# Twelve sorted passes over four experts in place of eight experts for every tile: a graph-attention and mixture-of-experts kernel on one core

## The chip, the cores and the metric

The kernel runs on one core of one Trainium2 chip. The metric is the device time of one execution in microseconds (us), and less is better. The core has five engines that run their own instruction streams and meet at semaphores: PE (matrix products), DVE (VectorE), ACT (ScalarE), POOL (GpSimd) and SP (SyncE, which here only issues DMAs).

## The reference, cut to what matters

The input is 1354 tokens of 256 features and a 1354 by 1354 adjacency matrix. A graph-attention layer comes first, then a feed-forward layer with a shared part and routed experts. Each token picks one of two groups by `argmax`, and two of the four experts of that group:

```python
x = x + gnn(layernorm(x), adj, W, a, wtrans)       # attention over the neighbours, twice (e and -e)
flat = layernorm(layernorm(x)) * ln_scale + ln_bias
out_shared = swiglu(flat @ shared_in_w.T) @ shared_out_w.T + shared_out_b
g_idx = argmax(flat @ group_gate_w.T + group_bias)           # G = 2 groups
e_sel = (flat @ expert_gate_w.T).reshape(S, 2, 4)[:, g_idx] + expert_bias[g_idx]
topv, topi = top_k(softmax(e_sel), 2)                        # 2 of 4 experts
topv = topv / (topv.sum() + 1e-8)
h_expert = swiglu(flat @ expert_in_w.T)                      # one hidden layer of 512 for all experts
routed = cnt @ expert_out_bias
for e in range(8):
    routed = routed + comb[:, e:e+1] * (h_expert @ expert_out_weight[e].T)
x = x + out_shared + routed
```

The hidden layer of the experts is shared; only the second product, 512 to 256, differs by expert. `comb` is zero for the six experts that a token did not pick.

## The kernel before, in words

The 1354 tokens are cut into T = 11 tiles of R = 124 rows (the last has 114). Products that need more than 16 bits of precision are made from a high and a low f16 part: `hi*hi`, `hi*lo` and `lo*hi`.

The start (about 50 us) loads and splits weights and makes what the attention needs. Then the work is a software pipeline: `tile(t, more)` does the attention of tile t and the feed-forward of tile f = t - 1, and `last_tile()` does the feed-forward of tile 10. Tile 1 stands apart (the last weights come in there), tiles 2 to 9 are a loop on each engine, tile 10 and `last_tile` follow it. The order of every engine is written out by hand, and each engine works strictly through its list.

In one `tile(t)` the steps that matter are these.

- `shifts(t, u)` on PE makes attention logits for a third (a unit u) of the columns; `scores` on DVE (L893) adds a ramp; `exps` and `highs` on ACT (L620, L625) take the exponential and its f16 part; `lows` on POOL (L512) makes the low part; `attend(t, u)` on PE (L1217, L1218, L1222) multiplies with the values.
- `tail_start`, `tail_middle`, `tail_end` on DVE (L901 to L929) normalise the result of tile t, with an exponential on ACT (`elu_part`, L633) and a power on POOL (`rstd`, L496) between. The last step writes `y` (L929), from which the next tile's `flat_transposes` (L1230) start. So `y` closes the ring from tile to tile.
- `flat_part` on ACT (L640, L643) and `flat_low` on POOL (L516) give the input of the feed-forward. `hidden(f, 0)` and `hidden(f, 1)` on PE (L1258) are the first layers of the shared part and of the experts. `tanhs` (ACT, L647), `swiglu` (DVE, L982 and L986), `hid_high` (ACT, L653) and `hid_low` (POOL, L521) turn them into the f16 pair `h_hi`, `h_lo`.
- `gate_start`, `gate`, `gate_end` on DVE (L938 to L973) make `comb`. `mask` on ACT (L562, L564) and two long reductions on DVE (`prepare_max`, L866) prepare the next tile's adjacency row; `ramps` (ACT, L615, eleven of them) and `mrow_copy` (L629) follow.
- `expert_pair(f, p)` on PE (L1294, L1295, L1298) multiplies the hidden layer with the weights of two experts: twelve matmuls of 512 columns into one bank. `add_pair` on DVE (L1010, L1013) adds the bank's two halves to `acc_o`, each times its column of `comb`. There are four pairs for every tile. Three of them stand at the end of `tile(t)`, the fourth at the start of the next. `shared_out` (L1275 to L1280) and `add_shared` (L992) are the shared part's second layer.
- `store(t)` on SP sends `acc_o` to `out` with two plain DMAs.

Of the kernel before, what the change touches and what calls it, by code (L numbers as in the profile page):

```python
# [19 lines left out]
P = 128  # L20
F32 = mybir.dt.float32
F16 = mybir.dt.float16
BF16 = mybir.dt.bfloat16
ALU = mybir.AluOpType
# [18 lines left out]
GATE_STEPS = 10  # L43


def gnn_moe_kernel(nc, x, adj, gat_w, gat_a, wtrans, ln_pair, sh_in, sh_out, sh_out_b,
# [19 lines left out]
    PAIR_BANK = [0, 2, 3, 1]  # L66


    END_ORDER = [0, 1, 3, 2], [0, 3, 2, 1]
    NPAIR = E // 2  # L70
# [5 lines left out]
    NORM_PARTS = [(0, 2), (2, 6), (6, 8), (8, T)]  # L76
    assert C == 256 and KH == 4 and E == 8 and T == 11 and LAST > 64 and 112 < LAST_R <= R

    with ExitStack() as ctx:
# [51 lines left out]
        tail_sb = sb("tail_sb", [P, 4, C])  # L131
        new, elu, x1, y = (tail_sb[:, n, :] for n in range(4))
# [21 lines left out]
        h_hi = sb("h_hi", [P, 2, KH, P], F16)  # L154
        h_lo = sb("h_lo", [P, 2, KH, P], F16)
        acc_o = sb("acc_o", [P, C])

        stage = sb("stage", [P, STAGES, 1024])
        words = [0]
# [10 lines left out]
        wt_lo = sb("wt_lo", [P, 2 * KC, C], F16)  # L170
        gw_sb = early(KC * C).rearrange("p (k c) -> p k c", c=C)
# [115 lines left out]
        comb_ready = sem("comb_ready")  # L287
        half_added = sem("half_added")
        pair_mm = sem("pair_mm")
        pair_used = sem("pair_used")  # L290
        out_stored = sem("out_stored")
# [30 lines left out]
        def t_is_end(t):  # L322

            return isinstance(t, int) and t == T - 1
# [48 lines left out]
        def _(sp):  # L373
# [40 lines left out]
            def store(t):  # L414

                if t_is_end(t):
                    sp.wait_ge(so_used, T)
                    for a, b in LAST_PARTS:
                        sp.dma_start(out[t * R + a:t * R + b, :], acc_o[a:b, :]).then_inc(out_stored, 16)
                else:  # L420
                    sp.wait_ge(pair_used, NPAIR * (t + 1))
                    for a, b in ROW_PARTS:
                        dst = out[t * R + a:t * R + b, :] if isinstance(t, int) else out[bass.ds(t * R + a, b - a), :]
                        sp.dma_start(dst, acc_o[a:b, :]).then_inc(out_stored, 16)

# [1011 lines left out]
```

## Time and profile before

| | |
|---|---|
| median of 3 runs | 374.19 us (373.9 to 375.12) |
| the profiled execution's own time | 375.38 us |
| its span, first to last instruction | 373.5 us |
| mean granted clock of PE | 0.973 |
| PE busy | 331.6 us, 89% |
| DVE busy | 303.6 us, 81% |
| ACT busy | 209.0 us, 56% |
| POOL busy | 158.9 us, 43% |

The profiled execution took 1.9 us more than its span, and 1.2 us more than the median. A busy PE is counted from the start of a matmul to its modelled end, and matmuls overlap, so what a matmul costs in a dense stretch is read from the distance between two starts.

### The profile page before, as it was taken

The numbers are of one execution on the slowest core, as the hardware profiler recorded it, in microseconds if no ns is written. First come the engines' busy times: TensorE is split into PE (matmuls) and PEld (weight loads), VectorE is DVE, ScalarE is ACT, GpSimd is POOL, SyncE is SP. The second block draws the span as 40 slices with busy tenths as digits, with TensorE's granted clock in tenths as the row PEclk, the third lists the DMA queues.
The fourth block names the chain that finished last, engine by engine and source line by source line (L and its number), as shares of the span: only waits on it lengthen the run. The fifth ranks groups of instructions, "written<-read, shape, count | busy, mean of one in ns | idle before, by whom it ended". The sixth has DMA issues, their size and how long they took to land.

```text
span 373.5 us, 8223 instructions
## 1 busy us (share of the span) xinstructions
PE 331.6 (89%) x2940; PEld 234.7 (63%) x2940; DVE 303.6 (81%) x761; ACT 209.0 (56%) x395; POOL 158.9 (43%) x142
## 2 busy tenths in 40 slices
PE   1696497688789999999999999999999999999997
PEld 0362246277349758758668668578578588487563
DVE  4868965897997779979989989989989877876564
ACT  2688389377427737637638547456466368362120
POOL 7199828352425514515425435335245155053120
PEclk9999699689899999999999999999999999999999
DMA  7979400053000201102002002002002000000000
GB/s 224 306 218 271 162 1 0 2 170 88 1 0 17 72 1 26 59 0 68 17 9 76 1 14 72 0 14 72 0 14 66 0 14 0 0 18 1 2 14 14
DMA packets 10367, 19.63 MB, mean 53 GB/s; under 512 B 1969, under 2 KB 7329, under 8 KB 10350
## 3 DMA queue, kind: packets, MB, share of 16 engines
q1 hardware_dynamic: 10344, 19.40, 18.2%
q8 instruction: 10, 0.16, 0.2%
q14 instruction: 7, 0.06, 0.0%
q10 hardware_dynamic: 6, 0.01, 0.0%
HBM read 18.01 MB, written 1.39 MB: 52 GB/s over the span
## 4 chain that ended last, share of the span: by engine, by line
PE 54%; DVE 23%; issue 11%; ACT 6%; DMA 4%; POOL 1%; SPq 1%; DVEq 0%; ACTq 0%
PE psum L1298 10%; PE psum L1294 9%; PE psum L1295 9%; DVE work L893 5%; PE psum L1258 4%; PE psum L1222 4%; PE psum L1217 4%; PE psum L1218 4%; DVE cmp_gt L957 3%; DMA stage<-ex_out 2%; PE psum L1205 2%; DMA work<-gat_a 2%; PE psum L1188 2%; DVE gact L982 1%; PE psum L1275 1%
## 5 line engine op out<-in xcount | busy, mean ns | idle before, releaser
L512 POOL TENSOR_TENSOR work<-work 128x992 f16<-128x992 f32 (+3 forms) x33 | 68.7, 2084 | 42.0 <-ACT work L625 42.0
L1294 PE MATMUL psum<-ew,h_hi 128*128 128x512 f16 x176 | 67.6, 384 | 2.7 <-ACT h_hi L653 2.7
L1295 PE MATMUL psum<-ew,h_hi 128*128 128x512 f16 x176 | 67.7, 385 | 0.0
L1258 PE MATMUL psum<-flat_hi,in_hi 128*128 128x124 f16 (+1 forms) x352 | 59.6, 220 | 0.6 <-POOL flat_lo L516 0.6
L1258 PE MATMUL psum<-flat_hi,in_lo 128*128 128x124 f16 (+1 forms) x352 | 59.6, 220 | 0.0
L1258 PE MATMUL psum<-flat_lo,in_hi 128*128 128x124 f16 (+1 forms) x352 | 59.6, 220 | 0.0
L1217 PE MATMUL psum<-v_hi,work 128*128 128x257 f16 x242 | 54.8, 273 | 0.0
L1218 PE MATMUL psum<-v_lo,work 128*128 128x256 f16 x242 | 54.8, 273 | 0.0
L521 POOL TENSOR_TENSOR h_lo<-hid,h_hi 128x496 f16<-128x496 f32 (+1 forms) x22 | 31.4, 1429 | 52.4 <-ACT h_hi L653 52.4
L1298 PE MATMUL psum<-ew,h_lo 128*128 128x512 f16 x176 | 45.3, 380 | 0.0
L866 DVE CUSTOM_DVE_ANT_0 ttr_out<-madj,t_row 128x1354 bf16<-128x1354 bf16 x22 | 37.3, 1694 | 6.3 <-issue 6.3
L893 DVE TENSOR_TENSOR work<-psum,ramp 128x496 f32<-128x496 f32 (+3 forms) x66 | 38.1, 619 | 2.4 <-issue 1.3
L620 ACT ACTIVATE work<-work 128x992 f32<-128x992 f32 (+3 forms) x33 | 31.4, 950 | 13.8 <-DVE work L893 13.7
L1010 DVE SCALAR_TENSOR_TENSOR acc_o<-psum,comb,acc_o 128x256 f32<-128x256 f32 x43 | 20.8, 484 | 20.5 <-PE psum L1298 19.2
L615 ACT ACTIVATE ramp<-s_row,t_ramp 128x124 f32 (+1 forms) x121 | 36.2, 383 | 1.7 <-DVE t_ramp L839 1.7
L1258 PEld LDWEIGHTS psum<-flat_hi,in_hi 128*128 128x128 f16 x352 | 35.7, 102 | 0.8 <-POOL flat_lo L516 0.6
L640 ACT ACTIVATE flat<-psum,lnsb 128x128 f32<-128x128 f32 x22 | 8.9, 454 | 48.9 <-PE psum L1230 48.9
L1258 PEld LDWEIGHTS psum<-flat_lo,in_hi 128*128 128x128 f16 x352 | 35.0, 99 | 0.2
L1258 PEld LDWEIGHTS psum<-flat_hi,in_lo 128*128 128x128 f16 x352 | 35.0, 100 | 0.0
L625 ACT ACTIVATE work<-work 128x992 f16<-128x992 f32 (+3 forms) x33 | 31.5, 955 | 3.0
L1222 PE MATMUL psum<-v_hi,work 128*128 128x257 f16 x242 | 32.0, 272 | 0.0
L496 POOL TENSOR_TENSOR mv<-mv,neg_half 128x1 f32<-128x1 f32 x11 | 6.1, 551 | 59.9 <-DVE mv L923 59.9
(186 smaller groups left out, 706.0 us busy)
## 6 DMA issues: line engine op xcount, KB each, us to landing
adj_sb<-adj SPq DMA_DIRECT2D x11, 592.4 KB
stage<-ex_out SPq DMA_DIRECT2D x8, 512.0 KB, 5.9
out<-acc_o SPq DMA_DIRECT2D x11, 112.0 KB
xall<-x SPq DMA_DIRECT2D x1, 1120.0 KB
xall<-x SPq DMA_DIRECT2D x2, 512.0 KB, 4.9
stage<-sh_in SPq DMA_DIRECT2D x2, 512.0 KB, 10.3
stage<-ex_in SPq DMA_DIRECT2D x2, 512.0 KB, 11.2
adj_sb<-adj SPq DMA_DIRECT2D x10, 63.5 KB
```

What stands on the lines that cost most here:

```text
L512: nc.gpsimd.tensor_tensor(scored(p_lo[:, u], t, u), scored(prob[:, u % 2], t, u), scored(p_hi[:, u], t, u), ALU.subtract).then_inc(plo_don ...
L615: nc.scalar.activation(ramp[:, j, 0:r], s_row[:, i], ACT.Relu, bias=t_ramp[:, j:j + 1], scale=1.0 - SLOPE).then_inc(ramp_ready, 1)
L625: nc.scalar.activation(scored(p_hi[:, u], t, u), scored(prob[:, u % 2], t, u), ACT.Copy).then_inc(phi_done, 1)
L866: prep.link(nc.vector.tensor_tensor_reduce(out=ttr_out[:, :], in0=madj[:, 0:N], in1=t_row[:, 0:N], scale=1.0, scalar=-2 * BIG, op0=(ALU.ad ...
L893: nc.vector.tensor_tensor(o3, q3, ramp[:, j0:j0 + n, 0:rows(t)], ALU.subtract if s else ALU.add).then_inc(z_done, 1)
L1217: mm(acc_ps[s][:, 0:VW], lhsT=p_hi[:, u, s, i], rhs=v_hi[:, j0 + j, s, 0:VW], start=(j0 + j == 0), stop=False)
L1218: mm(acc_ps[s][:, 0:C], lhsT=p_hi[:, u, s, i], rhs=v_lo[:, j0 + j, s, :], start=False, stop=False)
L1222: ins = mm(acc_ps[s][:, 0:VW], lhsT=p_lo[:, u, s, j * P:(j + 1) * P], rhs=v_hi[:, j0 + j, s, 0:VW], start=False, stop=(j0 + j == T - 1))
L1258: ins = mm(bank[:, c * P:c * P + rows(t)], lhsT=a[:, w, k, cols], rhs=b[:, k, 0:rows(t)], start=(n == 0), stop=(n == len(terms) - 1))
L1294: mm(bank, lhsT=h_hi[:, 1, k, :], rhs=ew[:, 0, k, cols], start=(k == 0), stop=False)
L1295: mm(bank, lhsT=h_hi[:, 1, k, :], rhs=ew[:, 1, k, cols], start=False, stop=False)
L1298: ins = mm(bank, lhsT=h_lo[:, 1, k, :], rhs=ew[:, 0, k, cols], start=False, stop=(k == KH - 1))
```

## The change

The experts' second layer is taken out of the tile. Each token's row (the expert hidden layer as f16 high and low parts, the sum so far, its four weights and its token number: 776 words) is written to a table `slots` in device memory, at a place that depends on its group: group 0 from the front, group 1 from the back. Rows are then read back in twelve passes of 128 consecutive slots; a pass takes only the four experts (two pairs) of one group, and its finished rows are scattered to `out`. A count of how many tokens of each group there are so far decides which group a pass takes and where it starts.

- PE: `expert_pair` runs twice for a pass in place of four times for a tile, with weight columns that are known only at run time (a register loaded by `pass_group`). `pass_transposes` turns the rows of a pass (eight transposes); `slot_counts` counts tokens with two small matmuls. `hidden_expert` has rows of tokens as its output: 12 matmuls of 512 columns in place of 48 of 124.
- DVE: two `add_pair` for a pass; `slots_from` is new; the last scaling of `comb` is gone from it.
- ACT: `pass_copy` copies 1024 f16 values of each partition out of PSUM for a pass.
- POOL: `group_of`, `row_keys_of`, `slots_of`, `choose` are new small operations; `store_rows` and `store_out` are indirect DMAs that POOL issues.
- SP: `sorted_rows` loads a number from `ctrl` and issues the load of 128 rows; the plain stores to `out` are gone.

Pass p runs LEAD = 4 tiles behind: passes 0 to 6 inside tiles 4 to 10, passes 7 to 11 in `last_tile`. The hardware loops are written out on all engines.

```diff
-    PAIR_BANK = [0, 2, 3, 1]
-    END_ORDER = [0, 1, 3, 2], [0, 3, 2, 1]
-    NPAIR = E // 2
+    PASSES = T + 1
+    LEAD = 4
+    LOOP_PASSES = T - LEAD
+    ROWS_BUF = 4
+        def pass_after(p):
+            return min(p + 2, T - 1)
...
+            def sorted_rows(p):
...
+                sp.wait_ge(pass_ctrl, p + 1)
+                sp.wait_ge(rows_out, 16 * (pass_after(p) + 1))
+                after(sp, out_stored[p % ROWS_BUF], 16 * (p // ROWS_BUF))
+                first = sp.value_load(ctrl[0:1, p, 0:1], min_val=0, max_val=SLOTS - P)
+                sp.dma_start(srow[p % ROWS_BUF], slots[bass.ds(first, P), :]).then_inc(rows_in[p % ROWS_BUF], 16)
...
+            def store_rows(t):
+                pool.wait_ge(slot_cast, t + 1)
+                pool.wait_ge(row_keys, t + 1)
+                pool.wait_ge(hlo_done[1], t + 1)
+                pool.wait_ge(so_used, t + 1)
+                pl.indirect_dma_start(slots, bass.IndirectOffsetOnAxis(ap=slot_u[0:rows(t), 0:1], axis=0),
+                                      tok_row[0:rows(t), :], None).then_inc(rows_out, 16)
...
             def tile(t):
                 f = t - 1
                 flat_low(f)
                 lows(t, 0)
                 lows(t, 1)
+                group_of(f)
                 hid_low(f, 0)
+                if t > LEAD:
+                    store_out(t - LEAD - 1)
                 lows(t, 2)
                 hid_low(f, 1)
-                if isinstance(t, int) and t == 1:
+                row_keys_of(f)
+                slots_of(f)
+                if f >= 2:
+                    choose(f - 2)
+                if t == 1:
                     weight_split(BY_POOL[-1])
                 rstd(t)
+                store_rows(f)
...
+            def pass_copy(p):
+                act.wait_ge(ht_tr, p + 1)
+                after(act, pair_mm, PAIRS * (p - 1))
+                nc.scalar.activation(ht[p % 2].rearrange("p a b -> p (a b)"), h_bank(p).bitcast(F16), ACT.Copy).then_inc(ht_done, 1)
...
                 if more:
                     ramps(t + 1)
+                if t >= LEAD:
+                    pass_copy(t - LEAD)
+                if more:
                     mrow_copy(t + 1)
                 elu_part(t)
...
+                slots_from(f)
+                tail_start(t)
                 add_shared(f)
-                tail_start(t)
-                add_pair(f, 0)
                 tail_middle(t)
-                add_pair(f, 1)
                 tail_end(t)
-                add_pair(f, *((END_ORDER[0][2], 2) if t_is_end(t) else (2,)))
+                if t >= LEAD:
+                    add_pair(t - LEAD, 0)
...
             def last_tile():
 
                 f = T - 1
                 flat_transposes(f)
-                expert_pair(f - 1, END_ORDER[0][3])
-                hidden(f, 1, first=True)
-                hidden(f, 0)
-                pe.wait_ge(acc_used, T)
-                gate_logits(f, last_logit_ps)
-                first, second, *others = END_ORDER[1]
-                expert_pair(f, first)
-                expert_pair(f, second)
+                expert_pair(T - LEAD - 1, 1, group_col[T - LEAD - 1])
+                gate_logits(f)
+                hidden_shared(f)
+                slot_counts(f)
+                hidden_expert(f)
+                pass_transposes(LOOP_PASSES)
                 counts(f)
-                for p in others:
-                    expert_pair(f, p)
                 shared_out(f)
+                for p in range(LOOP_PASSES, PASSES):
+                    if p > LOOP_PASSES:
+                        pass_transposes(p)
+                    col = pass_group(p)
+                    expert_pair(p, 0, col)
+                    expert_pair(p, 1, col)
```

How the order on an engine moves is seen best in its rows. A row is a line of the kernel, the operation, what it writes and reads, its shape, how often it stands there in a run, and in brackets the semaphores that it waits for.

PE, before, the last pairs of the program, in `last_tile` (ew are the expert weights, h_hi and h_lo the hidden layer):

```order
L1264 MATMUL psum<-ident_h,cnt 128x128 [waits hid_shared,cnt_ready]
L1294 MATMUL psum<-ew,h_hi 128x512 [waits hid_shared,hhi_expert]
L1295 MATMUL psum<-ew,h_hi 128x512
...
L1298 MATMUL psum<-ew,h_lo 128x512 [waits hlo_expert]
L1298 MATMUL psum<-ew,h_lo 128x512 x3
L1294 MATMUL psum<-ew,h_hi 128x512 [waits cnt_copied,hhi_expert]
L1295 MATMUL psum<-ew,h_hi 128x512
...
L1275 MATMUL psum<-so_hi,h_hi 128x256 [waits pair_used,cnt_copied,hhi_shared]
```

PE, of the change, the seam between pass 7 and pass 8 in `last_tile` (stage holds the rows of a pass, wt_hi and wt_lo now hold its turned hidden layer, ctrl the group):

```order
L1537 MATMUL psum<-ew,wt_lo 128x512
L1538 MATMUL psum<-ew,wt_lo 128x512
L1512 MATMUL psum<-ident_h,stage 128x128 [waits z_done,rows_in0]
L1512 MATMUL psum<-ident_h,stage 128x128 x7
L1518 TENSOR_LOAD ctrl [waits pass_ctrl]
L1518 ISA x2
L1536 ISA [waits ht_done,pair_used,hid_expert]
L1536 MATMUL psum<-ew,wt_hi 128x512
L1537 ISA
L1537 MATMUL psum<-ew,wt_hi 128x512
L1538 MATMUL psum<-ew,wt_hi 128x512
```

Before, pair followed pair and waited for nothing but its bank. Now each of the passes 8 to 11 starts with transposes that wait for its rows, and its first pair stands behind them and waits for ACT's copy. `ISA` rows are register operations of PE's sequencer.

POOL, before, the whole of tile 10:

```order
L516 TENSOR_TENSOR flat_lo<-flat,flat_hi 128x256 [waits flat_h]
L512 TENSOR_TENSOR work<-work 128x8x114 [waits phi_done] x2
L521 TENSOR_TENSOR h_lo<-hid,h_hi 128x4x124 [waits hhi_shared]
L512 TENSOR_TENSOR work<-work 128x2x3x114 [waits phi_done]
L521 TENSOR_TENSOR h_lo<-hid,h_hi 128x4x124 [waits hhi_expert]
L496 TENSOR_TENSOR mv<-mv,neg_half 128x1 [waits stats1]
```

POOL, of the change, the second half of tile 5, from the shared part's low half to the store of rows (L577 is `lows`, L589 the experts' low half, L561 the power):

```order
L587 TENSOR_TENSOR h_lo<-hid,h_hi 128x4x124 [waits hhi_shared,group_chain]
L676 TENSOR_SCALAR key_f<-stage,turn 128x1 [waits pass_ctrl,rows_in0]
L678 CAST key_u<-key_f 128x1 [waits key_chain]
L681 DMA out<-stage,key_u 1354x256 [waits pair_used,key_chain]
L577 TENSOR_TENSOR work<-work 128x2x3x124 [waits phi_done]
L589 TENSOR_TENSOR tok_row<-hid,tok_row 128x512 [waits hhi_expert]
...
L643 CAST slot_u<-slot 128x1 [waits slot_done]
L651 TENSOR_TENSOR reach<-moved,slot 128x1 [waits slot_done]
...
L656 TENSOR_SCALAR ctrl<-base_f 128x1
L561 TENSOR_TENSOR mv<-mv,neg_half 128x1 [waits stats1]
L665 DMA slots<-tok_row,slot_u 1590x776 [waits hlo_expert,so_used,row_keys,slot_cast]
```

POOL's list of a tile grows from seven instructions to twenty-six. The scatter to `out` now stands ahead of the third `lows`, and eleven small operations stand between the experts' low half and the power that `y` waits for.

## Rows read from the trace of the kernel before

**Rows 1.** The page: the span, and busy time of each engine.
```profile
span 373.5 us, 8223 instructions
PE 331.6 (89%) x2940; PEld 234.7 (63%) x2940; DVE 303.6 (81%) x761; ACT 209.0 (56%) x395; POOL 158.9 (43%) x142
```

**Rows 2.** Windows, tile by tile: length, busy us and instructions of each engine, clock, DMA.
```profile
76.50:103.50 27.00, 21.68 (x198) 17.26 (x199) 24.01 (x45) 16.20 (x30) 13.08 (x9) 0.87 0.31 90
211.21:238.15 26.94, 26.32 (x245) 19.43 (x243) 24.00 (x63) 16.13 (x32) 10.63 (x7) 1.00 0.10 30
318.79:344.85 26.06, 26.06 (x244) 19.40 (x243) 19.38 (x53) 10.01 (x18) 8.84 (x7) 1.00 0.02 7
```

**Rows 3.** Timeline of PE, first matmul of two successive pairs: start, duration, instruction.
```profile
212.02 0.38 PE L1294 MATMUL psum<-ew,h_hi 128*128 128x512 f16 x1
...
214.61 0.38 PE L1294 MATMUL psum<-ew,h_hi 128*128 128x512 f16 x1
```

**Rows 4.** Timeline of DVE, a tile of the loop from the end of `y`.
```profile
216.43 0.40 DVE L929 TENSOR_SCALAR tail_sb<-tail_sb,mv 128x256 f32<-128x256 f32 x1
217.41 0.48 DVE L1010 SCALAR_TENSOR_TENSOR acc_o<-psum,comb,acc_o 128x256 f32<-128x256 f32 x1 [0.57 <-PE psum L1298]
218.62 1.26 DVE L893 TENSOR_TENSOR work<-psum,ramp 128x496 f32<-128x496 f32 x2 [0.21 <-issue]
220.64 0.48 DVE L1010 SCALAR_TENSOR_TENSOR acc_o<-psum,comb,acc_o 128x256 f32<-128x256 f32 x1 [0.76 <-PE psum L1298]
...
225.16 2.08 DVE L957 TENSOR_TENSOR cmp_gt<-cmp_gt,cmp_eq 128x64 f32<-128x64 f32 x1
230.61 0.90 DVE L973 TENSOR_SCALAR comb<-comb,route 128x8 f32<-128x8 f32 x1
233.74 0.67 DVE L986 SCALAR_TENSOR_TENSOR hid<-psum,gact 128x496 f32<-128x496 f32 x1
237.69 0.43 DVE L992 SCALAR_TENSOR_TENSOR acc_o<-psum,tail_sb 128x256 f32<-128x256 f32 x1
```

**Rows 5.** Timeline of POOL: two `lows`, the power, a small operation.
```profile
225.09 2.08 POOL L512 TENSOR_TENSOR work<-work 128x992 f16<-128x992 f32 x1 [0.84 <-ACT work L625]
232.00 2.45 POOL L512 TENSOR_TENSOR work<-work 128x744 f16<-128x744 f32 x1 [0.52 <-ACT work L625]
215.63 0.55 POOL L496 TENSOR_TENSOR mv<-mv,neg_half 128x1 f32<-128x1 f32 x1 [5.68 <-DVE mv L923]
17.86 0.23 POOL L490 TENSOR_SCALAR rs<-mv 128x3 f32<-128x3 f32 x1 [1.88 <-DVE mv L783]
```

**Rows 6.** Timeline of ACT, the same tile.
```profile
221.06 1.03 ACT L625 ACTIVATE work<-work 128x992 f16<-128x992 f32 x1
228.35 1.43 ACT L564 ACTIVATE madj<-madj,minus_big 124x1354 bf16<-124x1354 bf16 x1
234.53 0.62 ACT L653 ACTIVATE h_hi<-hid 128x496 f16<-128x496 f32 x1 [1.97 <-DVE hid L986]
235.05 3.27 ACT L615 ACTIVATE ramp<-s_row,t_ramp 128x124 f32 x11
```

**Rows 7.** Timelines of the end: `y` of tile 10, the last sum, the last store.
```profile
349.33 0.40 DVE L929 TENSOR_SCALAR tail_sb<-tail_sb,mv 128x256 f32<-128x256 f32 x1
370.79 0.42 DVE L1064 SCALAR_TENSOR_TENSOR acc_o<-psum,acc_o 128x256 f32<-128x256 f32 x1 [0.35 <-PE psum L1280]
371.24 0.65 SPq L419 DMA_DIRECT2D out<-acc_o x2
```

**Rows 8.** DMA issues on the page: KB each, median us from issue to landing.
```profile
stage<-ex_out SPq DMA_DIRECT2D x8, 512.0 KB, 5.9
xall<-x SPq DMA_DIRECT2D x1, 256.0 KB, 2.9
```

**Rows 9.** Windows of 3 us around a pause of PE (columns as in rows 2).
```profile
63.00:66.00 3.00, 0.00 (x0) 0.00 (x0) 2.92 (x6) 2.68 (x10) 2.92 (x2) 1.00 0.00 0
...
69.00:72.00 3.00, 2.58 (x9) 1.27 (x10) 2.59 (x9) 2.89 (x5) 0.00 (x0) 0.50 0.02 5
```

More of the change, by code:

```diff
@@ L130, in gnn_moe_kernel @@
                       for h in range(2))
[L131 to L132 removed]
+        tail_sb = sb("tail_sb", [P, 5, C])
+        new, elu, y = (tail_sb[:, n, :] for n in range(3))
+        x1s = [tail_sb[:, 3 + n, :] for n in range(2)]
         bn = sb("bn", [P, 6])
@@ L442, in _ @@
+            for p in range(LOOP_PASSES, PASSES):
+                sorted_rows(p)
+            for n in range(ROWS_BUF):
+                sp.wait_ge(out_stored[n], 16 * len(range(n, PASSES, ROWS_BUF)))
         @block.gpsimd
@@ L546, in _ @@
             rstd(0)
-            tile(1)
-            with pool.Fori(2, T - 1) as t:
+            sort_start()
+            for t in range(1, T):
                 tile(t)
-            tile(T - 1)
-            flat_low(T - 1)
-            hid_low(T - 1, 1)
-            hid_low(T - 1, 0)
+            last_tile()
         @block.scalar
@@ L712, in last_tile @@
                 flat_part(f)
+                route_exp(f)
+                tanhs(f, 0)
+                hid_high(f, 0)
                 tanhs(f, 1)
                 hid_high(f, 1)
-                tanhs(f, 0)
-                hid_high(f, 0)
-                route_exp(f)
                 cnt_copy(f)
+                for p in range(LOOP_PASSES, PASSES):
+                    pass_copy(p)
             v_high(0)
@@ L752, in _ @@
             tile(1, True)
-            with act.Fori(2, T - 1) as t:
-                tile(t, True)
-            tile(T - 1, False)
+            for t in range(2, T):
+                tile(t, t < T - 1)
             last_tile()
@@ L1113, in _ @@
                                            op0=ALU.mult, op1=ALU.subtract).then_inc(bias_done, 1)
-            tile(1, True)
-            with dve.Fori(2, T - 2) as t:
-                tile(t, True)
-            tile(T - 2, True)
-            tile(T - 1, False)
+            for t in range(1, T):
+                tile(t, t < T - 1)
             last_tile()
@@ L1393, in _ @@
             mrow_part(1)
-            tile(1, True)
-            with pe.Fori(2, T - 1) as t:
-                tile(t, True)
-            tile(T - 1, False)
+            for t in range(1, T):
+                tile(t, t < T - 1)
             last_tile()
```

453 lines of the change are left out of this document (314 added, 139 removed).

## The prediction

> **What bounds the kernel now.** I read the page first, then windows cut at the tiles' edges, then the timelines of PE, DVE, POOL and ACT over one tile, and last the end. The page gives a span of 373.5 us with PE busy 89% [rows 1]. The windows say where: a tile of the loop takes 26.94 us and PE is busy in 26.32 of them at full clock, DVE in 24.00; POOL (10.6) and ACT (16.1) have room [rows 2]. So PE bounds the nine tiles from 2 to 10, and DVE is close behind. After `y` of tile 10 ends at 349.7 there are 23.8 us left, 21.5 of them to the last sum [rows 7].
>
> One pair costs PE 2.59 us (214.61 - 212.02), twelve matmuls at 0.216 [rows 3]. Four pairs are 10.4 of a tile's 26.9. That is the prize. All 44 pairs are 114 us; the change runs 24, so PE gives up 20 times 2.59 = 52 us and gets some 6 back (transposes).
>
> **What the change does to a tile with a pass (4 to 9).** PE: -5.2 for two pairs, +0.5 for eight transposes of 128 columns (at the 0.055 us of a 124 to 128 column matmul, a quarter of 0.216), +0.1 for counting. 26.9 becomes 22.3. The experts' first layer stays (48 matmuls of 124 columns, or 12 of 512: the same columns). PE's register load and register operations have no row in this trace; I bound them by 0 and 1 us a pass, and take 0 in the loop, where PE waits at that place anyway (the paragraph on ACT).
>
> So the ring from `y` to `y` decides, and it runs through DVE. In the loop it has two halves [rows 4]. From the end of `y` (216.83) to the end of the second `swiglu` (234.41) are 17.6 us. In it stand a wait of 0.57 for a pair (gone: pass pair 0 is ready by then), 0.21 of issue, a wait of 0.76 for the other pair (it stays, at about 1.0: PE still has transposes and 2.59 between `y` and that pair's end), and the last product of the gate, 0.90 (gone). 17.6 - 0.57 - 0.21 - 0.90 + 0.25 = 16.2. From there to the next `y` are 26.93 - 17.6 = 9.35. Two `add_pair` of 1.04 stand in it; removing them saves 2.1, but they covered the waits for ACT's exponential and POOL's power (0.55 and its semaphores, [rows 5]), of which 0.75 comes back, and `add_shared` (0.43) now covers the other. With 0.2 for `slots_from` and 0.2 for seams I get 9.35 - 2.1 + 0.75 + 0.4 = 8.4. Sum 24.6.
>
> ACT gets `pass_copy`: 1024 elements, and 992 take 1.03 [rows 6], so 1.05. It stands behind `ramps`. From the end of `swiglu`: `hid_high` 0.1 + 0.6, `ramps` 3.3, copy 1.05, so 5.0; `new` for the exponential is ready after 3.55 + 1.8 = 5.3. Just covered. PE's first pair of the pass waits for it too: it starts at 5.1 after `swiglu` and ends at 7.7, before `y` at 8.4. PE idles some 2 us there, and that hides the register load.
>
> POOL is the engine to fear. Small operations cost 0.23 and a semaphore seam of 0.08 [rows 5]. Seventeen of them are 5 us; the indirect DMAs have no row. SP's issue of two plain ones takes 0.65 [rows 7], the longest POOL instruction of a tile 2.45 [rows 5]; I bound one by 0.3 and 3.0 us and take 1.2, nearer to the issue since only a list of rows has to be made. POOL goes from 10.6 to 18 us a tile: not full, but it is a queue. The scatter to `out` stands before the third `lows`: that low part is needed by `attend` about 19 us after `y`, and POOL gets there at 18.5 to 19.2. Then come the experts' low half (1.3), four keys (1.0), the slot cast (0.3) and `choose` (1.8): 23.5 to 24, where the power is wanted at 23.4. I add 0.4: **25.0 a tile**. Six tiles: -11.6 us.
>
> There is one more row to weigh. DVE's L957 compares 64 elements and takes 2.08 us in the loop; it starts 0.07 after a POOL product and ends with it, and a POOL product of 744 elements takes 2.45 where one of 992 takes 2.08 [rows 4, 5]. The two engines block each other. By the Trainium skill (SBUF — State Buffer, the reading of its diagram) the shared port pair goes to whoever starts first, for the whole instruction; the trace agrees. The same page warns that a DMA issued from GpSimd is starved while DVE holds the pair ("The 'DVE blocks DMA' trap"). That speaks against this change, and is a rival below. More POOL work also means more such blocks; the 0.4 holds what I expect of them.
>
> **Tiles without a pass.** Tile 1 is held by late weights and DVE's splitting of them, not by pairs. Its tail loses one `add_pair` of 1.04 ahead of `y`, and the first scores of tile 2 no longer wait for pairs. POOL's preparations (memsets and masks, some 3 us) fit ahead of its first `flat_low`. I take -1.5 (bounds -3, +2). Tiles 2 and 3: PE falls to 17 us and DVE to 21. But the ring goes on through ACT, whose list between `y` and the second `swiglu` adds up to 13 us (the two long exponential pairs 4.1, four times 1.03, `mask` 2.8, its second half 1.43 [rows 6], behind the shifts, the third pair 1.7, the rest), then 8.4 as above: 22.7. PE now pauses for 5 to 6 us before each `y`, and after such a pause the granted clock is 0.50 [rows 9], the 1.2 GHz level, so the next first layer takes up to 2.6 more. I take 24.5: -2.4 each, **-4.9** (bounds 21 and 27 a tile). Tile 10 has no preparation; PE bounds it at 26.06 with DVE at 19.4 [rows 2], and without two pairs it takes 22.5: **-3.5**.
>
> **The end.** Here the change gives back. Before, four pairs of tile 10 and one of tile 9 lay behind `y`(10). Now five passes of two pairs do, and they are chained. Counted from the end of `y`(10):
> - first layers done at 9.5 (transposes 0.5, pair 2.6, logits 0.6, twice 2.6, seams). The experts' `swiglu` ends at 11.8, ACT's high half at 12.6, `cnt_copy` at 12.9, `shared_out` (13 matmuls) at 14.4, `add_shared` at 14.9.
> - POOL has the keys and the slot at 15.4 and issues the store of 114 rows (354 KB). Issue 1.2, landing by the loads of 256 and 512 KB, 2.9 and 5.9 us [rows 8], about 3.5: 20.
> - SP loads its number and issues the load of pass 8 (397 KB), 4.5 us: 24.5. Meanwhile PE has done pass 7 by 19.6 and pauses 5 us.
> - passes 8 to 11 each take 0.5 (transposes) + 1.25 (ACT's copy and two seams) + 5.2 = 6.95, since the transposes of the next pass stand behind the pairs of this one: 27.8, so 52.3. The pause drops PE to the lower clock for part of pass 8 [rows 9]: +1.8.
> - `add_pair` 1.1, the scatter's issue 1.2 and landing 2.1: **58.5**, against 23.8: **+34.7** (bounds 52 and 64).
>
> By the Trainium skill (DMA: Bandwidth & Descriptors, Anatomy of one DMA) a DMA from GpSimd takes about 2.0 us plus its bytes at 436 GB/s. An estimate by that page for the 354 KB store is 2.8 us, issue in, against my 4.7, and the end would come to 56.6; no row here has such a DMA.
>
> **The sum.** 373.5 - 1.5 - 4.9 - 11.6 - 3.5 + 34.7 = 386.7 us of span, +13.2. The profiled execution took 375.38, so 388.6 for one like it; the median of the runs lies 1.2 below it, 374.19 + 13.2 = **387.4**. I say 387.
>
> **The rivals.**
> - *Deeper loop, faster (0.16).* The ring does not hold at DVE's 24.6, since DVE's 4 us of blocks (L957, L973 and two others) shrink when they meet POOL elsewhere, and a tile falls to PE's 22.3. Six tiles give 27.8, tiles 2 and 3 give 8, tile 10 gives 4, and with a short end of 54 (+30): 373.5 - 1.5 - 39.8 + 30.2 = 362. For it: PE's work is really gone. Against it: DVE loses only 3 of its 24 busy us. The point that decides: with the end at +34.7 and the other tiles as above, six tiles must give 24.8, a tile below 22.8.
> - *POOL becomes the bound (0.15).* An indirect issue takes 3 us, or DVE starves it. Then `lows` is 1.8 late, the power 3 late, and a tile with a pass takes 27.5: +3.4 in place of -11.6, and the five issues and landings of the end add 4: 406. For it: POOL's list quadruples and is in series with `y`. Against it: its sum is 18 us.
> - *PE's registers cost (0.06).* Sixteen register operations for a pass, at 0.1 each in the open, 1.6 us for each of twelve passes, 19 us at most: 395 to 405. Against it: a 512-column matmul gives the sequencer 0.216 us to run ahead in.
> - *The round trip is late in the loop too (0.03).* A pass's rows must land within 16 us of `y`; store and load need about 10.
>
> **How the numbers follow.** A difference of under 0.3% (1.1 us) can't be told from none. My case, 0.57, has its own range 378 to 397. Faster cases hold 0.16, no change 0.03, slower ones 0.81. For 8 in 10 the range must take in most of the POOL and register cases and the mild half of the faster one: 369 to 403.
>
> **What would show each step.** `y` to `y` near 25 in tiles 4 to 9 and 24.5 in 2 and 3; PE busy down by some 46 us; POOL near 18 us a tile, with the power waiting for POOL's own queue; PE idle about 5 us once after pass 7 and 1.2 to 1.3 before each later pass; 58 us from the last `y` to the end. I am wrong if an indirect issue takes much more or less than 1.2 us, if DVE's blocks change by over 1 us a tile, or if PE's matmuls with a register in the address come further apart than 0.216.

## The result: 10% slower, outside the range of the prediction

| | before | changed |
|---|---|---|
| median, first comparison | 374.65 us (4 runs, 373.9 to 376.29) | 413.46 us (4 runs, 412.88 to 416.16) |
| profiled span | 373.5 us | 411.3 us |
| PE, POOL busy | 331.6, 158.9 us | 315.1, 241.5 us |
| `y` of tile 10 ends at | 349.7 us | 346.8 us |
| from there to the end | 23.8 us | 64.5 us |

The ratio is 1.104 (95% interval 1.101 to 1.108). I had predicted 387, with 369 to 403 as the range. Slower was right, the size was not.

The changed kernel's page, where [rows 1] stood for before:

```profile
span 411.3 us, 7294 instructions
PE 315.1 (77%) x2422; PEld 213.6 (52%) x2422; DVE 285.3 (69%) x721; ACT 219.7 (53%) x407; POOL 241.5 (59%) x375
```

Its windows by tile, columns as in [rows 2]: tile 2, tile 8, tile 10, the end. (The expectation of choose_late calls this tile 8 "tile 7".)

```profile
108.10:135.35 27.25, 21.07 (x161) 16.38 (x161) 21.17 (x54) 15.93 (x31) 14.52 (x18) 0.81 0.14 39
...
269.34:296.30 26.96, 23.05 (x201) 16.41 (x198) 20.96 (x58) 16.95 (x32) 17.31 (x26) 1.00 0.21 58
323.90:346.80 22.90, 21.96 (x195) 16.09 (x192) 15.39 (x48) 10.78 (x18) 15.70 (x27) 1.00 0.15 42
346.80:411.30 64.50, 43.26 (x254) 22.42 (x254) 17.34 (x47) 9.26 (x15) 22.71 (x56) 0.90 0.17 52
```

In tile 8 the busiest engine works 23.05 of 26.96 us; before, PE worked 26.32 of 26.94 [rows 2]. PE gave up its work, and the tile did not get shorter. When no engine is full, the waits are what to read. Two stand out in the changed kernel (columns: who waits, for whom, us in total, times, the longest).

```profile
PE psum L1494 <- DVE slot L1202: 17.3, 9, 5.5
PE psum L1422 <- POOL work L577: 13.4, 8, 2.3
```

The first is `shared_out`, which waits for `slot_done`, the result of DVE's `slots_from`; and that stands on DVE behind both swiglus and `prepare_shift`. The second is `attend`, which waits for the third `lows`. POOL in tile 8 shows why that one is late:

```profile
286.48 1.09 POOL L681 DMA_INDIRECT out<-stage,key_u  x1 [0.83 <-POOL key_u L678]
287.61 1.93 POOL L577 TENSOR_TENSOR work<-work 128x744 f16<-128x744 f32 x1
...
295.29 0.58 POOL L561 TENSOR_TENSOR mv<-mv,neg_half 128x1 f32<-128x1 f32 x1 [0.88 <-DVE mv L1121]
296.53 1.44 POOL L665 DMA_INDIRECT slots<-tok_row,slot_u  x1 [0.66 <-issue]
```

The scatter's issue takes 1.09 us and sits 0.83 idle before that; the `lows` starts 18.3 after `y` (269.34), where before it started 15.2 after (232.00 - 216.83, [rows 4, 5]). The power, L561, waits for DVE and not for POOL's own queue.

At the end PE waits twice for a load of rows, 4.52 and 5.53 us:

```profile
359.94 0.62 PE L1512 MATMUL psum<-ident_h,stage 128*128 128x128 f16 x8 [4.52 <-DMA stage<-slots]
361.07 0.37 PE L1494 MATMUL psum<-so_hi,h_hi 128*128 128x256 f16 x1 [0.46 <-ACT cnt_t L853]
...
374.85 1.04 PE L1512 MATMUL psum<-ident_h,stage 128*128 128x128 f16 x8 [5.53 <-DMA stage<-slots]
```

The first one is pass 7's, and I had not seen it. Its transposes stand ahead of `shared_out`, so the last store of rows waited too. The DMA part (median us from issue to landing) says why the rows are late:

```profile
stage<-slots SPq DMA_DIRECT2D x12, 388.0 KB, 3.2
out<-stage,key_u POOLq DMA_INDIRECT x12, 2.5
slots<-tok_row,slot_u POOLq DMA_INDIRECT x11, 9.3
```

The store of rows lands after 9.3 us (5.6 for the last tile's 114 rows), the load of as many bytes after 3.2. The single DMA records show how a store is shared out. They carry two rows each, and a share with an odd number of rows closes with a record of one row. A store of 124 rows has four such closing records, each followed by a small semaphore packet, so it went in four shares of 31 rows; a store of 114 rows has six. The scatter to `out` of 128 rows closes with sixteen semaphore packets.

### The profile page after: what moved, and what is told of

The parts are those of the page before. It is cut to its first block, busy times and chain, and to the rows that moved or that the text cites. A ratio compares the mean times of both kernels' runs of the same rounds, so it can differ in the third digit from the quotient of the medians.

```text
span 411.3 us, 7294 instructions
## 1 busy us (share of the span) xinstructions
PE 315.1 (77%) x2422; PEld 213.6 (52%) x2422; DVE 285.3 (69%) x721; ACT 219.7 (53%) x407; POOL 241.5 (59%) x375
## 4 chain that ended last, share of the span: by engine, by line
PE 32%; issue 18%; POOL 17%; DVE 13%; ACT 11%; DMA 8%; SPq 1%; POOLq 0%; DVEq 0%; ACTq 0%
PE psum L1454 7%; PE psum L1536 4%; PE psum L1537 4%; PE psum L1538 4%; DMA slots<-tok_row,slot_u 4%; POOL work L577 3%; ACT madj L743 3%; POOL tok_row L589 3%; PE psum L1405 2%; DVE work L1089 2%; DMA stage<-ex_out 2%; PE psum L1422 2%; PE psum L1417 2%; PE psum L1418 2%; POOL h_lo L587 2%
## 5 line engine op out<-in xcount | busy, mean ns | idle before, releaser
L577 POOL TENSOR_TENSOR work<-work 128x992 f16<-128x992 f32 (+3 forms) x33 | 66.4, 2020 | 31.6 <-ACT work L806 31.4
L1062 DVE CUSTOM_DVE_ANT_0 ttr_out<-madj,t_row 128x1354 bf16<-128x1354 bf16 x22 | 39.0, 1774 | 11.8 <-issue 11.8
L1422 PE MATMUL psum<-v_hi,work 128*128 128x257 f16 x242 | 32.7, 276 | 13.4 <-POOL work L577 13.4
L587 POOL TENSOR_TENSOR h_lo<-hid,h_hi 128x496 f16<-128x496 f32 (+1 forms) x11 | 19.5, 1777 | 32.2 <-ACT h_hi L835 32.1
L1454 PE MATMUL psum<-flat_hi,in_hi 128*128 128x124 f16 (+1 forms) x176 | 36.2, 243 | 1.3 <-POOL flat_lo L581 1.3
L796 ACT ACTIVATE ramp<-s_row,t_ramp 128x124 f32<-128x124 f32 (+1 forms) x121 | 36.1, 382 | 1.7 <-DVE t_ramp L1035 1.7
L1454 PE MATMUL psum<-flat_lo,in_hi 128*128 128x124 f16 (+1 forms) x176 | 36.1, 243 | 0.0
L1454 PE MATMUL psum<-flat_hi,in_lo 128*128 128x124 f16 (+1 forms) x176 | 35.9, 243 | 0.0
L1422 PEld LDWEIGHTS psum<-v_hi,work 128*128 128x128 f16 x242 | 22.9, 97 | 18.7 <-POOL work L577 15.6
L681 POOL DMA_INDIRECT out<-stage,key_u x12 | 12.9, 1074 | 32.1 <-DVE stage L1215 25.4
L1494 PE MATMUL psum<-so_hi,h_hi 128*128 128x256 f16 x44 | 15.1, 358 | 17.8 <-DVE slot L1202 17.3
L1182 DVE SCALAR_TENSOR_TENSOR gact<-gact,psum 128x512 f32<-128x512 f32 (+2 forms) x22 | 14.9, 677 | 15.0 <-ACT gact L829 14.9
L1417 PEld LDWEIGHTS psum<-v_hi,work 128*128 128x128 f16 x242 | 23.6, 97 | 2.7
L1418 PEld LDWEIGHTS psum<-v_lo,work 128*128 128x128 f16 x242 | 23.6, 97 | 2.5
L1405 PE MATMUL psum<-mrow,madj 128*128 128x248 f16 (+1 forms) x121 | 19.9, 287 | 5.0 <-DVE work L1089 3.1
```

The lines of the kernel that those rows point to most:

```text
L577: nc.gpsimd.tensor_tensor(scored(p_lo[:, u], t, u), scored(prob[:, u % 2], t, u), scored(p_hi[:, u], t, u), ALU.subtract).then_inc(plo_don ...
L587: nc.gpsimd.tensor_tensor(h_lo[:, :, 0:r], by_chunk(hid, r), h_hi[:, :, 0:r], ALU.subtract).then_inc(hlo_done[w], 1)
L796: nc.scalar.activation(ramp[:, j, 0:r], s_row[:, i], ACT.Relu, bias=t_ramp[:, j:j + 1], scale=1.0 - SLOPE).then_inc(ramp_ready, 1)
L1062: prep.link(nc.vector.tensor_tensor_reduce(out=ttr_out[:, :], in0=madj[:, 0:N], in1=t_row[:, 0:N], scale=1.0, scalar=-2 * BIG, op0=(ALU.ad ...
L1405: ins = mm(q_ps[:, j, :, 0:rows(t)], lhsT=madj[:, (j0 + j) * P:(j0 + j + 1) * P], rhs=mrow[:, :, 0:rows(t)], start=True, stop=True)
L1417: mm(acc_ps[s][:, 0:VW], lhsT=p_hi[:, u, s, i], rhs=v_hi[:, j0 + j, s, 0:VW], start=(j0 + j == 0), stop=False)
```

## The experiments

I call a seam a place where one engine waits because what it needs stands late in another engine's list. My theory was that the ring from `y` to `y` is held by two seams, the `slot_done` wait and the scatter ahead of `lows`, and the end by late rows and by passes that don't overlap. The rivals were PE itself, POOL's queue ahead of the power, and the longer program. Every run has its own y-to-y times: the ends of DVE's last tail product (L1128, the old L929). "End" is from the last of them to the end of the span. These columns come from the one profiled execution of a run, the medians from all of them, and a ratio is to the kernel before as it ran in the same rounds. For small differences look at the medians first: the profiled execution of ten took 370.89 us, 1.9 less than its median, those of nine and six_shift 377.32 and 383.31, 2.7 and 2.1 more.

| run | median us | ratio to before (95%) | tiles 2, 3 | tiles 4 to 9 | end |
|---|---|---|---|---|---|
| before | 374.65 | 1 | 26.1, 27.1 | 26.2 to 26.9 | 23.8 |
| the change | 413.46 | 1.104 (1.101 to 1.108) | 27.3, 27.3 | 25.9 to 27.6 | 64.5 |
| early_slot | 408.56 | 1.091 (1.085 to 1.097) | 25.4, 24.8 | 25.9 to 28.1 | 64.4 |
| store_early | 403.42 | 1.078 (1.074 to 1.083) | 26.8, 26.9 | 24.8 to 25.8 | 63.8 |
| loop_both | 395.69 | 1.057 (1.053 to 1.061) | 25.8, 24.9 | 24.5 to 26.0 | 64.3 |
| quarter | 402.22 | 1.074 (1.071 to 1.078) | 27.3, 27.3 | 25.9 to 29.9 | 49.0 |
| choose_late | 416.74 | 1.111 (1.108 to 1.115) | 27.1, 27.2 | 26.5 to 27.9 | 64.4 |
| unrolled | 373.50 | 0.998 (0.996 to 0.999) | 25.5, 26.7 | 26.8 | 23.9 |
| end_seven | 409.01 | 1.091 (1.088 to 1.095) | 26.9, 27.2 | 25.9 to 27.5 | 60.7 |
| end_pipe | 408.15 | 1.087 (1.080 to 1.094) | 27.3, 27.3 | 25.9 to 27.6 | 60.0 |
| pad128 | 407.67 | 1.087 (1.082 to 1.092) | 27.2, 27.3 | 25.9 to 27.6 | 58.2 |
| all5 | 386.44 | 1.032 (1.029 to 1.036) | 25.4, 24.8 | 24.5 to 25.9 | 54.9 |
| all5_quarter | 382.92 | 1.021 (1.018 to 1.024) | 24.8, 25.9 | 25.0 to 26.9 | 43.1 |
| six_shift | 381.19 | 1.016 (1.011 to 1.020) | 24.7, 24.7 | 24.1 to 25.8 | 55.6 |
| six_copy | 384.42 | 1.028 (1.024 to 1.032) | 24.8, 25.8 | 24.5 to 24.9 | 53.5 |
| eight | 378.49 | 1.009 (1.006 to 1.013) | 24.8, 24.6 | 24.1 to 24.6 | 51.7 |
| nine | 374.67 | 1.001 (0.999 to 1.003) | 24.8, 24.8 | 23.4 to 24.8 | 52.7 |
| ten | 372.81 | 0.995 (0.994 to 0.997) | 23.8, 23.8 | 22.6 to 23.9 | 51.7 |

### The two seams of the loop

**early_slot** moves one line of DVE's `tile`:

```diff
                     prepare_max(0)
+                slots_from(f)
                 swiglu(f, 1)
...
-                slots_from(f)
                 tail_start(t)
```

> Of the changed kernel one thing moves: DVE's slots_from stands ahead of the experts' swiglu in place of after prepare_shift, so that PE's shared_out no longer waits for a result that DVE makes last. Main theory (the ring is held by PE waiting at shared_out for slot_done, 2.3 to 2.5 us in tiles 2 and 3, about 1 in tiles with a pass): y to y falls from 27.3 to about 25 in tiles 2 and 3 and by 0.5 to 1 in tiles 4 to 10, 404 to 408 us in all. Rival (the wait is slack, since the exponential and the power end later anyway): under 0.3 a tile, 412 to 414.

**store_early** moves POOL's scatter:

```diff
                 lows(t, 0)
+                if t > LEAD:
+                    store_out(t - LEAD - 1)
                 lows(t, 1)
...
-                if t > LEAD:
-                    store_out(t - LEAD - 1)
                 lows(t, 2)
```

> Of the changed kernel one thing moves: POOL's scatter to out (two small operations and an indirect DMA) stands between the first and second lows in place of ahead of the third. Main theory (the scatter holds up the third lows by 2.5 us, PE's attend waits 2.3 for it, and so does the ring): tiles 5 to 10 fall by 1 to 1.5 us each, 405 to 408 in all. Rival (POOL's total is what counts, or DVE's blocks only move to another instruction): under 0.3 a tile, 411 to 414. It could lose if the second lows, now 2.5 late, is waited for by attend: +1 a tile.

**loop_both** has both.

> Both moves at once: slots_from ahead of the experts' swiglu and the scatter to out ahead of the second lows. Main theory: what the two give adds up, tiles 2 and 3 near 25, tiles 5 to 10 near 25, 398 to 403 in all. Rival (they hide each other, or a third wait takes their place): no better than the better of the two.

The same two waits as above, in early_slot, store_early and loop_both:

```profile
PEld psum L1422 <- POOL work L577: 19.5, 7, 3.6
PE psum L1422 <- POOL work L577: 17.6, 7, 3.4
...
PE psum L1494 <- DVE slot L1202: 0.3, 1, 0.3
```

```profile
PE psum L1494 <- DVE slot L1202: 23.8, 9, 5.5
...
PE psum L1422 <- POOL work L577: 1.8, 3, 0.9
```

```profile
PE psum L1422 <- POOL work L577: 1.7, 3, 0.9
...
PE psum L1494 <- DVE slot L1202: 0.9, 1, 0.9
```

Each edit takes its own wait away and lets the other grow: from 13.4 to 17.6, and from 17.3 to 23.8. So early_slot won mainly in tiles 2 and 3, where no pass stands; my 0.5 to 1 us for each later tile did not come, and tile 5 even went from 26.2 to 28.1. Singly the edits gave 4.9 and 10.0 us, together 17.8, which is more than their sum. early_slot at 408.6 just missed its range, and store_early (403.4) and loop_both (395.7) came out below the 405 to 408 and the 398 to 403 that I had expected. Two seams in one ring hide each other.

### Was it PE, POOL's queue, or the longer program?

**quarter** runs `for k in range(1)` in `expert_pair` in place of `range(KH)`: three matmuls for twelve.

> The changed kernel with only the first of the four quarters of the hidden layer multiplied in every expert pair: three matmuls in place of twelve, so three quarters of the routed experts' product are left out. PE loses 1.94 us a pair, 46.7 us over the 24 pairs. Main theory (in the loop PE is no bound, the end is a chain): tiles 4 to 9 fall by under 1 us each although PE gives up 3.9 in each, the end falls by 4 times 3.9 and less, 385 to 395 in all. Rival (PE still bounds the tile, through its queue): 3 to 3.9 a tile and the end too, 370 to 375.

PE lost 3.9 us a tile, and only tiles 7 and 8 got shorter, by 0.5 and 1.0 us (tile 8 at a clock of 1.00 in both), so PE was no bound; that part held. The end fell by 15.4 us, as expected. But 402.2 lies outside what either side expected. Tiles 5 and 9 grew, from 26.2 and 27.6 to 29.9 and 28.8; without that the run would have come to some 397, still above the 385 to 395, a range that I had set too low. Tile 5, of quarter and then of the change:

```profile
188.50:218.36 29.86, 24.19 (x175) 17.99 (x175) 23.43 (x58) 17.18 (x32) 17.48 (x27) 0.77 0.19 54
188.50:214.70 26.20, 22.16 (x193) 15.89 (x193) 20.87 (x59) 16.95 (x32) 17.46 (x27) 1.00 0.21 62
```

The granted clock is 0.77 over that tile, where the change had 1.00 with all its matmuls: parts of the tile run at the lower level of 1.2 GHz. PE is busy for longer with 18 matmul rows fewer. It had paused for 2.15 us ahead of the `y` that starts this tile, where the change paused for 0.21, and from 192 to 196 us it runs at 0.50. (In tile 9 the clock was 0.82 against 0.88.)

**all5_quarter** shows the same beside all5, with 18 matmul rows fewer and a longer tile (first the line of all5, tile 8, then that of all5_quarter, tile 8):

> All five edits, and again only the first quarter of the hidden layer in every expert pair (three matmuls for twelve, so three quarters of the routed product are left out). In the kernel with all five, PE waits only 0.5 and 1.3 us in tile 8 of 24.5. Main theory now: with the seams gone PE bounds the loop again, so tiles 4 to 9 fall from 24.5 by 1 to 2.5 us, to 22 to 23.5, where ACT's and DVE's chain takes over; the end falls by some 15; 358 to 364 in all. Rival (PE is still not the bound): tiles within 0.3 of 24.5, 370 to 373.

```profile
258.81:283.32 24.51, 22.34 (x193) 16.01 (x193) 19.79 (x59) 16.95 (x32) 17.33 (x27) 1.00 0.21 64
```

```profile
263.16:289.50 26.34, 21.91 (x175) 16.90 (x175) 20.37 (x59) 17.18 (x32) 17.37 (x27) 0.82 0.19 60
```

Windows of 2 us inside that tile of all5_quarter, after `y` and ahead of the next:

```profile
265.00:267.00 2.00, 1.80 (x11) 1.48 (x11) 1.70 (x4) 1.90 (x3) 0.66 (x1) 0.50 0.34 132
267.00:269.00 2.00, 2.00 (x22) 2.00 (x20) 1.93 (x6) 1.54 (x3) 1.56 (x1) 0.50 0.38 76
...
287.00:289.00 2.00, 0.59 (x5) 0.29 (x3) 1.28 (x6) 0.00 (x0) 1.05 (x3) 0.73 0.00 0
```

PE is busy 0.59 of 2 us ahead of `y`, and behind `y` its first layers run at 0.50. At 382.9 the run missed both its ranges, 358 to 364 and 370 to 373: the end fell by 11.8 us, but tiles 5, 6, 8 and 9 grew by 1.8 to 2.4 us each, at a clock of 0.82. Taking work away from PE is no clean test of whether PE is the bound: it takes the clock with it.

**choose_late** puts the six operations of `choose` behind `rstd(t)` and `store_rows(f)`.

> Of the changed kernel one thing moves: POOL's six small operations of choose stand behind the power and the store of rows, not ahead of the power. Rival theory (POOL's queue ahead of the power is late, as my prediction allowed 0.4 a tile for): y to y falls by 1 to 2 us in tiles 4 to 9, 402 to 408 in all. Main theory (the power waits for DVE; POOL was idle 0.9 before it in tile 7): within 0.3 a tile, 412 to 414.

It is 3.3 us slower than the change, above both its ranges. The power came no sooner, since it waits for DVE. But `choose` now stands ahead of the next tile's `flat_low`, and PE's waits for that went from 1.3 to 2.9 us in all; the rest of the 3.3 is not traced. So POOL's list ahead of the power cost nothing, as the 0.88 of idle time there had said. My 0.4 for it was wrong, and so was the place where I looked for POOL's harm.

**unrolled** is the kernel before with its five hardware loops written out.

> The kernel before with its hardware loops written out on all five engines, as the change has them, and nothing else. Rival theory (part of the loss is the longer program: instructions must be fetched): tiles 2 to 9 grow by 0.5 us or more each, 378 to 385. Main theory (none of the loss comes from it): 373.5 to 375.5.

At 373.5 the longer program costs nothing, and even gives 0.25%.

### The end

**end_seven**: `pass_transposes(LOOP_PASSES)` behind `shared_out(f)`. **end_pipe**:

```diff
-                    if p > LOOP_PASSES:
+                    if p == LOOP_PASSES + 1:
                         pass_transposes(p)
                     col = pass_group(p)
                     expert_pair(p, 0, col)
+                    if LOOP_PASSES < p < PASSES - 1:
+                        pass_transposes(p + 1)
                     expert_pair(p, 1, col)
```

**pad128** stores all 128 partitions; a second edit, not shown, gives the padding rows a slot out of range, and the bounds check drops them:

```diff
-  pl.indirect_dma_start(slots, bass.IndirectOffsetOnAxis(ap=slot_u[0:rows(t), 0:1], axis=0),
-                        tok_row[0:rows(t), :], None).then_inc(rows_out, 16)
+  pl.indirect_dma_start(slots, bass.IndirectOffsetOnAxis(ap=slot_u[:, 0:1], axis=0),
+                        tok_row[:, :], None, bounds_check=SLOTS - 1, oob_is_err=False).then_inc(rows_out, 16)
```

> Only the end differs from the changed kernel: PE's transposes of pass 7 stand behind the shared part's second layer of tile 10, not ahead of it. Main theory (they wait 4.5 us for pass 7's rows, and with them the shared product, the last store of rows and passes 8 to 11): the end falls by 3.5 to 4.5 us, 409 to 410 in all. Rival (the last store waits for the keys and POOL's list anyway): under 1 us, 412.5 to 414.

> Only the end differs: from pass 9 on, a pass's transposes stand between the two pairs of the pass before it, so that ACT's copy is made while PE multiplies. Main theory (passes 9 to 11 each pay 1.9 us of transposes and of waiting for ACT's copy in the open): the end falls by 3 times 1.4 to 1.9, 408 to 410 in all. Rival (PE's pairs wait for DVE's add_pair to empty the banks instead): under 1.5 us, 412 to 414.

> POOL's indirect store of rows covers all 128 partitions in place of 124 (the four rows of padding get a slot number out of range and are not written). Theory A (a count of rows that 16 does not divide is spread over few DMA engines: the records of the 124-row store end on 4 engines, those of the 128-row scatter on 16): the landing falls from 9.3 to 3.5 to 5 us, the end by 3 to 5 us, since the load of pass 7 and the last store are both in it: 408 to 411 in all. Theory B (DVE's instructions hold up the descriptors that GpSimd makes): the landing stays within 1 us of 9.3, and the time at 412 to 414.

All three shorten the end, by 3.8, 4.5 and 6.3 us; pad128's part is above the 3 to 5 us that I had expected. Its store of rows (count, ns of the issue, shortest, median and longest, first and last start):

```profile
L666 POOL DMA_INDIRECT slots<-tok_row,slot_u x11: 1055/1117/1272, 108.7 to 362.9; - x11
...
DMA to landing us min/median/max: 3.1/3.2/3.3
```

It lands after 3.2 us in place of 9.3, for the same 124 rows written, and under the same DVE work. So it was the number of rows that the DMA covers and not DVE. pad128 adds the bounds check too, but the change's own store of 114 rows, which has none, lands after 5.6. The Trainium skill ("DMA: Bandwidth & Descriptors", section "Why a DMA increments its semaphore by 16 and not by 1") says that a DMA is spread over the largest count of engines up to 16 that divides the slowest dimension of both its sides, which makes 4 for 124 rows, 6 for 114 and 16 for 128. The four and six closing records above, and the landings of 9.3, 5.6 and 3.2 us, agree.

**all5** holds these three and the two of the loop.

> All five edits at once: slots_from early, the scatter early, pass 7's transposes behind the shared product, the transposes of passes 9 to 11 inside the pass before, and the store of rows over 128 partitions. Main theory: the parts add up, 12 us of the loop and 10 of the end, 388 to 395 in all, still above the kernel before. Rival (one serial chain remains, and they hide each other): 398 to 406.

It came to 386.4, better than the 388 to 395 expected, and is still 3.2% above the kernel before. The end fell by 9.6 us; the three edits singly sum to 14.6, since end_seven and pad128 both cut the wait for the rows of pass 7.

### What holds the tile once the seams are gone

**six_shift** is all5 with `shifts(t, 2)` ahead of `attend(t, 0)` on PE, **six_copy** is all5 with ACT's `pass_copy` ahead of the ramps. **eight** has both, and in `last_tile` ACT's `cnt_copy` ahead of the experts' high part, and POOL's keys and slots ahead of the experts' low part, with the scatter of pass 6 behind the last store.

> All five edits and one more: PE's third shifts of a tile stand ahead of the first attend. If the ring runs from PE's shifts through ACT's mask to the experts' swiglu, a tile with a pass falls from 24.5 by 0.5 to 1.5 us, 376 to 383 in all; if not, 386.

> All five edits and one more: ACT's copy of a pass stands ahead of the eleven ramps. PE's first pair waited 1.3 us for it and DVE's y did not wait for PE; so if DVE's chain holds the ring, nothing changes in the tiles but for 25.9 in two of them, 383 to 387 in all; if PE holds it, 1 to 1.3 a tile, 376 to 379.

> All five edits and three more: PE's third shifts stand ahead of the first attend, so that ACT's mask can start 1.8 us earlier; ACT's copy of a pass stands ahead of the ramps, so that PE's first pair does not wait 1.3 us for it; in the last tile ACT's copy of the counts comes before the experts' high part, and POOL's keys and slots before the experts' low part and the scatter of pass 6 behind the last store. Expected if these are the next waits on the ring: a tile with a pass at 23.0 to 23.5 in place of 24.5, the end 2 to 3 us shorter, 370 to 378 in all, about the kernel before. Rival (they are covered by other waits): 383 to 387.

six_copy takes PE's wait of 1.3 us for ACT's copy out of the loop, and its tiles stay at 24.5; only the two odd ones of 25.9 come down. So not PE but the chain of DVE and ACT holds a tile of all5. six_shift feeds this chain, PE's shifts, ACT's `mask`, the experts' swiglu, and most of its tiles go to 24.2. That is 0.3 less, where I had expected 0.5 to 1.5, though its median of 381.2 lies in the range. eight reached 378.5, just above the 370 to 378 expected, with its tiles at 24.2 and not 23.0 to 23.5. Two rows of it, of DVE and POOL, show what was left:

```profile
242.05 1.56 DVE L1062 CUSTOM_DVE_ANT_0 ttr_out<-madj,t_row 128x1354 bf16<-128x1354 bf16 x1
```

```profile
242.27 1.56 POOL L626 TENSOR_SCALAR slot_from<-seen,slot_turn,slot_low 128x1 f32<-128x1 f16 x1
```

An operation on one element of each partition, which takes 0.34 us elsewhere, takes 1.56 beside DVE's long reduction, and PE's `slot_counts` and DVE's swiglu wait behind it. **nine** makes the scatter's keys in POOL's gap ahead of the first `lows`; **ten** also moves the counting of groups (the diff is ten against eight):

```diff
+                if t > LEAD:
+                    keys_of(t - LEAD - 1)
                 lows(t, 0)
                 if t > LEAD:
-                    store_out(t - LEAD - 1)
+                    store_out(t - LEAD - 1, keys=False)
+                group_of(f)
                 lows(t, 1)
-                group_of(f)
```

> The kernel with eight edits, and POOL makes the keys of its scatter ahead of the first lows, where it waited 1.7 us, in place of right ahead of the scatter. POOL gets to the second lows 1.0 to 1.4 us earlier, and slot_from, which took 1.56 us while DVE's long reduction held it up, comes before that reduction. If that blocking holds the tile at 24.2, it falls to 23.0 to 23.8, 371 to 376 in all, which would pass the kernel before; if the blocks only move to other instructions, 377 to 379.

> As the run with the keys early, and the counting of groups on POOL stands ahead of the second lows. The same question: if POOL's place relative to DVE's reductions decides, 370 to 376; if the blocks only move, or the second lows is now late for attend, 377 to 382.

Both came out within their first range. nine's later tiles take 23.5 us, ten's 23.6, and ten also shortens tiles 2 to 4 in its profile; how much of that comes from the two executions that were profiled is open, since the medians lie only 1.9 us apart. ten, tile 7:

```profile
224.21:247.83 23.62, 22.01 (x193) 16.11 (x193) 20.41 (x59) 16.82 (x32) 17.30 (x27) 1.00 0.22 69
```

`slot_from` is back at 0.34 us there:

```profile
232.76 0.34 POOL L626 TENSOR_SCALAR slot_from<-seen,slot_turn,slot_low 128x1 f32<-128x1 f16 x1
```

```profile
235.93 2.32 DVE L1071 CUSTOM_DVE_ANT_0 ttr_out<-madj,t_row 128x1354 bf16<-128x1354 bf16 x1
```

But now DVE's reduction is the one held up, 2.32 us for 1.56. So POOL's order was worth 0.6 us a tile; how much of that is the block and how much the gap that the early keys fill, these runs don't tell apart.

In ten, `y` of tile 10 ends 32.2 us before that of the kernel before, and the end gives 27.9 of them back (51.7 for 23.8). ten takes 372.8 us and passes both kernels: 0.5% below the kernel before (0.3 to 0.6%), and 10% below the change. The kernel before with its loops written out (373.5) ran in other rounds, and the intervals of the two ratios overlap, so whether sorting pays against that one stays open.

## Why the prediction missed, step by step

The span came out at 411.3 where the sum gave 386.7: `y` of tile 10 came 18.6 us later than in my sum, and the end took 6.0 more. Of the 18.6, 11.3 are the tiles with a pass and 5.5 are tiles 2 and 3. Another 1.7 are a slip: I took 26.94 for every tile before, but tiles 2 and 9 took 26.1 and 26.2 and left less to win.

- **Tile 1** (-1.5): measured 35.1 for 36.7, right. **Tile 10** (22.5): 22.9, right.
- **Tiles 2 and 3** (24.5 each): 27.3 each. I built the ring from ACT's list and the clock, and put the new wait of `shared_out` at nothing. I should have asked what stands on DVE ahead of `slots_from`: both swiglus and `prepare_shift`. PE sits 2.54 us there in tile 2, and then runs `shared_out` at a granted clock of 0.51:

```profile
129.10:132.10 3.00, 3.00 (x15) 1.97 (x15) 1.75 (x6) 0.27 (x1) 0.41 (x2) 0.51 0.00 0
```

- **The tile with a pass** (25.0): 25.9 to 27.6, 11.3 us over six tiles. This is the step that failed by most. The same new wait is in it (2.2 us in tile 4, 1.0 in tile 8). And the scatter ahead of the third `lows` was put at nothing: I had POOL there at 18.5 to 19.2 after `y` and called that in time for an `attend` at about 19. POOL came at 18.3, but `lows` still took 1.9, PE wanted its result at 17.9, and waited 2.3. Before, that `lows` was done 17.6 after `y`. With both waits gone (loop_both) tiles 4 to 9 take 24.5 to 26.0, around my 25.0. What I charged instead, 0.4 for POOL ahead of the power, cost nothing.
- **A pass's register operations** (0 in the loop): right; matmuls with a register in the address stand 0.216 apart in dense stretches. **The indirect issue** (1.2): 1.03 to 1.6, about right, but with 0.3 to 0.8 idle before it, which I had not counted. **PE busy** was to fall by some 46 us and fell by 16.5. The mean granted clock fell from 0.973 to 0.897, and a matmul at the lower level is busy for longer; how much of the gap that fills I did not work out.
- **The end** (58.5): 64.5. The chain of passes was nearly right (6.95 each; 7.1 to 7.2 from pass 9 on, and the lower clock cost pass 8 some 2.4 where I had 1.8). What failed by most is a wait that I put at nothing: whether pass 7's rows are there. I had weighed the round trip against the 16 us of a tile and given it 0.03. But pass 7's store, begun at the last `y`, landed after 9.3, its load took 3.2, and PE wanted it 8.6 after `y` and waited 4.5. So the last store was issued 18.6 after `y` and not 15.4. Its landing was mis-sized as well: 1.2 of issue and 3.5 from loads of like size [rows 8] make 4.7 (and the other estimate 2.8), measured 5.6.
- **The rivals.** "Deeper loop, faster" asked for a tile below 22.8 in tiles 4 to 9; only tile 4 of ten gets there (22.6). "POOL becomes the bound" had the nearest number, 406, and one half of its mechanism: the third `lows` was late, but by its place in the list and not by an issue of 3 us. The other half, a late power, did not come: POOL was idle 0.88 before it.
- **DVE starving the indirect DMAs**, the warning that I took up from the Trainium skill ("SBUF — State Buffer"), does not show here: pad128's landings lie between 3.1 and 3.3 us beside the same DVE work.

The predicted 387 is what the change takes once the seams are out (all5, 386.4). Part of that is luck, since all5 also has a better order in the end than the change that I priced (54.9 against my 58.5). But in the main I had priced the work and not the order.

## What to carry to other kernels

When work is taken from the engine that bounds a loop, the next bound can be no engine but the order of the queues, as here. List every wait that the change adds, and for each ask what the releasing instruction stands behind on its own queue. Fix such seams together, since one alone hides in the other. And check the round trip of a DMA at the last iteration, where the consumer comes sooner than in the loop.

## What the runs showed of the hardware

- An indirect store of 124 rows (about 3 KB each) lands after 9.3 us, one of 114 rows after 5.6, and one over 128 rows, four of them dropped by a bounds check, after 3.2.
- PE with fewer matmuls can take longer for a tile (26.3 in place of 24.5 us, with a granted clock of 0.82 in place of 1.00), since its pauses cost it the upper clock level afterwards.
- A POOL operation on one element of each partition took 1.56 us in place of 0.34 beside DVE's reduction over 1354 elements: in the program's order it is cheap or dear by what DVE does at that moment.
